# Gate, up and query/key matmuls as four matmuls of 32 weight columns each

## The edit

A new helper issues a matmul whose weights are 128 columns wide as four matmuls of 32 columns, each into the 32 partitions of the PSUM bank that its columns belong to, all with the same moving operand. The query/key product and the gate and up product go through it. The values, the order and the semaphores stay as they were.

```diff
+        def columns4(out_, w, moving, start, stop):
+
+            for c in range(4):
+                r = slice(32 * c, 32 * c + 32)
+                ins = pe.matmul(out_[r, :], w[:, r], moving, start=start, stop=stop)
+            return ins
...
-                ins = pe.matmul(out_[:, :], view(X0, NT * c + tt, [[16, 128]]), w, start=(p == 0), stop=ends)
+                ins = columns4(out_[:, :], view(X0, NT * c + tt, [[16, 128]]), w, p == 0, ends)
...
-                ins = pe.matmul(out_[:, :], wsgu[:, p, o:o + 128], hT_of(b, k)[:, p, :], start=(p == 0), stop=ends)
+                ins = columns4(out_[:, :], wsgu[:, p, o:o + 128], hT_of(b, k)[:, p, :], p == 0, ends)
```

## The computation

```python
def attn(x):                              # B, T, C, H, D = 4, 2048, 256, 16, 16
    q, k, v = x @ Wq.T + bq, x @ Wk.T + bk, x @ Wv.T + bv
    zq, zk = q @ Wproj.T, k @ Wproj.T     # one number per token and head
    # per head: ctx_i = sum_j max(0, 1 - |zq_i - zk_j| / bw) * v_j / T
    return ctx

def ffn(x):                               # 8192 tokens, E = 64 experts, top 8
    gu = x @ shared_gate_up_w             # 256 -> 2 * 512
    shared = silu(gu[:, :512]) * gu[:, 512:] @ shared_down_w
    shared = shared * sigmoid(x @ shared_gate_w)
    # the 8 best experts of each token, weighted, at most 128 tokens per expert
    return y + shared

x = x + layernorm(attn(layernorm(x)))
x = x + layernorm(ffn(layernorm(x)))
```

## Baseline

| | |
|---|---|
| median of three runs | 2266.43 us (2262.64 to 2271.38) |
| profiled execution: its time, its span | 2260.92 us, 2259.6 us |
| TensorE matmul busy | 2072.2 us, 92% |
| TensorE weight load busy | 776.3 us, 34% |
| VectorE busy | 1924.0 us, 85% |
| ScalarE busy | 1848.6 us, 82% |
| GpSimd busy | 1007.0 us, 45% |
| mean granted TensorE clock | 0.986 of full speed |
| chain that ended last | PE 60%, DVE 23%, DMA 5%, POOL 5%, issue 4%, ACT 2% |
| of it: L1005, L949, L912 | 31%, 9%, 6% |

### Its profile

The page is one execution under the profiler, slowest core; times in us unless marked ns, Lnnn a source line. Parts: engine busy times, 40 slices in busy tenths (PEclk is TensorE's granted clock), DMA queues, the critical chain, the costliest instruction groups (busy, mean ns, idle before and its releaser), DMA issues.

```text
span 2259.6 us, 33457 instructions
## 1 busy us (share of the span) xinstructions
PE 2072.2 (92%) x13040; PEld 776.3 (34%) x13040; DVE 1924.0 (85%) x2848; ACT 1848.6 (82%) x1236; POOL 1007.0 (45%) x478
## 2 busy tenths in 40 slices
PE   6889989988999999996899999968999999899967
PEld 4333233322322332221223332212323324577743
DVE  4798899797999999999999999999999997654427
ACT  3699999997999999999999999999899997122214
POOL 1111020030219458453285485433764664377757
PEclk9999999999999999999999999999999999999989
DMA  6425333514440302131202021312120204799989
GB/s 239 170 66 196 115 123 120 201 56 152 144 143 13 108 22 87 40 126 57 94 23 97 22 89 40 124 57 94 33 87 22 93 17 117 168 246 237 225 220 310
DMA packets 184547, 259.45 MB, mean 115 GB/s; under 512 B 22728, under 2 KB 162632, under 8 KB 176200
## 3 DMA queue, kind: packets, MB, share of 16 engines
q1 hardware_dynamic: 169904, 237.84, 31.9%
q0 software_dynamic: 12288, 18.88, 4.4%
q10 hardware_dynamic: 2200, 0.60, 0.1%
HBM read 187.25 MB, written 70.03 MB: 114 GB/s over the span
## 4 chain that ended last, share of the span: by engine, by line
PE 60%; DVE 23%; DMA 5%; POOL 5%; issue 4%; ACT 2%; SPq 1%; DVEq 0%; POOLq 0%; ACTq 0%
PE ps L1005 31%; DVE TB L1547 12%; PE ps L949 9%; PE ps L912 6%; PE ps L957 4%; DVE TB L1565 4%; DMA y_rows<-ZB 2%; DVE st L1278 2%; ACT TB L1219 2%; PE ps L894 1%; PE ps L1120 1%; PE ps L933 1%; PE ps L1097 1%; POOL rs L1713 1%; POOL y_rows L1865 1%
## 5 line engine op out<-in xcount | busy, mean ns | idle before, releaser
L1219 ACT ACTIVATE TB<-ZB,nzk 128x2048 f32<-128x2048 f32 x884 | 1690.5, 1992 | 127.0 <-PE ps L1005 81.4
L1005 PE MATMUL ps<-TB,V 128*32 128x512 f32 x8192 | 1040.7, 603 | 93.5 <-DVE TB L1547 83.7
L1547 DVE TENSOR_SCALAR TB<-TB 128x2048 f32<-128x2048 f32 x884 | 1049.8, 1222 | 49.2 <-ACT TB L1219 47.9
L1724 POOL TENSOR_TENSOR scr<-ebase,scr 128x256 f32<-128x256 f32 x12 | 514.0, 42836 | 0.0
L1005 PEld LDWEIGHTS ps<-TB,V 128*32 128x32 f32 x8192 | 198.0, 109 | 706.9 <-DVE TB L1547 345.0
L1565 DVE TENSOR_SCALAR TB<-ZB,held 128x2048 f32<-128x2048 f32 x280 | 364.4, 1339 | 0.0
L949 PE MATMUL ps<-XF,wsgu 128*128 128x512 f32 x512 | 274.8, 629 | 3.9 <-DVE Sq L1301 3.9
L1694 POOL TENSOR_SCALAR ve<-mv 128x4 f32<-128x4 f32 x44 | 56.6, 1286 | 416.8 <-DVE mv L1282 416.0
L1722 POOL TENSOR_TENSOR scr<-ebase,scr 128x4 f32<-128x4 f32 x12 | 47.1, 3927 | 367.8 <-DVE scr L1416 367.8
L1005 PE MATMUL ps<-TB,held 128*32 128x512 f32 x1120 | 149.3, 605 | 11.3 <-DVE TB L1565 11.3
L1251 ACT ACTIVATE ZB<-ps 128x128 f32<-128x128 f32 x64 | 17.7, 277 | 166.9 <-PE ps L1097 166.9
(11 more groups left out here) (202 smaller groups left out, 1771.3 us busy)
## 6 DMA issues: line engine op xcount, KB each, us to landing
ZB<-zq_rows SPq DMA_DIRECT2D x64, 1024.0 KB, 5.8
scr<-fused_w SPq DMA_DIRECT2D x32, 512.0 KB, 3.8
TB<-y_rows SPq DMA_DIRECT2D x24, 512.0 KB, 8.1
TB<-in_egu_w SPq DMA_DIRECT2D x44, 256.0 KB, 3.6
y_rows<-zero SPq DMA_DIRECT2D x20, 512.0 KB, 4.8
fused_w<-TB SPq DMA_DIRECT2D x4, 2048.0 KB, 13.7
scr<-fused_w SPq DMA_DIRECT2D x32, 256.0 KB, 2.7
XF<-in_x SPq DMA_DIRECT2D x24, 256.0 KB, 5.1
```

The source lines that it names most:

```text
L1005: ins = pe.matmul(ps[k][32 * c:32 * c + 32, :], w, tile(e)[:, 512 * c:512 * c + 512], start=(first_of[q, j] == e), stop=(last_of[q, j] == e))
L1219: act.activation(tile(e), zrow(head), ACT.Abs, bias=nzk[b][:, kb * H + g:kb * H + g + 1], scale=1.0).then_inc(s_abs, 1)
L1547: dve.tensor_scalar(tile(n), tile(n), 1.0, 1.0, ALU.min, ALU.subtract).then_inc(s_bump, 1)
L1724: pool.tensor_tensor(E4[:, :, 0:64], view(ebase[:, 0:1], 0, [[0, 4], [0, 64]]), E4[:, :, 0:64], ALU.pow).then_inc(s_ex, 1)
```

## On the chip

The kernel now needs 2.5% less time.

The changed kernel takes 2209.94 us (median of four runs, 2204.80 to 2215.78) against 2264.75 us before (median of four runs, 2262.64 to 2271.38): ratio 0.9754, 95% interval 0.9721 to 0.9787. It is 55 us faster; the forecast was 2230 us with a range of 2194 to 2257 us. The profiled execution took 2211.08 us.

The account below looks back on a forecast made before the run. TensorE was taken to set the pace wholly only from 1600 to 1750 us, with ScalarE's 72 us idle from 400 to 1750 us bounding the gain there; 2266 - 36 - 4 + 4 = 2230 us, range 2194 to 2257 us.

Parts of the forecast that it names:

- The price of a change of form: Among the bump steps: going into full width and out again costs TensorE about 0.3 us per gate or up visit.
- The four parts run side by side though they share one moving tile: At each visit among the steps: four parts overlap as a step's do, so the visit costs 0.88 us.
- the way to a slower time: At 288 visits: four matmuls run in turn, 2.6 us more each, near 3000 us; chance of over 0.5% slower 0.06.
- The query/key matmuls at the same price of 0.3 us, and 4 us for the 200 us ahead of 400 us: Among the steps: 96 query/key matmuls counted at 0.3 us each; the 200 us before 400 us may add 4 us.
- Half of the idle time of ScalarE comes back: From 400 to 1750 us: of at most 72 us that ScalarE idles, half, 36 us, is won.
- A change of form gained by each of the 32 gate and up units in the tail, at 0.3 us, of which 4 us lengthen the kernel: In the tail, among full-width matmuls: 10 us more TensorE work, 4 us counted, as data transfers set most of it.
- the size of the gain in the stream: In the bump-step stream: 36 us won from 400 to 1750 us plus 4 us from the 200 us ahead.

## Looking back

### Why the prediction was right, and where its sizes were off

The main cause of the measured outcome: a matmul of 128 weight columns between two bump steps, which are four matmuls of 32 columns each, made TensorE change its form twice, to full width and back, and the pair of such a matmul (a visit) and the step behind it took 0.34 us longer than two steps for each gate or up matmul and 0.44 us for each query/key matmul. With the 128 columns issued as four matmuls of 32 this is gone; the stream of bump steps ends 54.6 us sooner in the trace, and the kernel takes 2209.94 us instead of 2264.75 us.

- **The price of a change of form**, predicted at 0.3 us: right for gate and up. Visit and step took 2.05 us before and 1.71 us after, from start to start. With two matmuls of 64 columns in the place of four of 32 the pair took 2.01 us and the kernel 2253.83 us, so a split that does not match the steps brings little. And in the tail, the part of the kernel behind the last bump step, where the same matmuls stand among full-width ones, the four of 32 made TensorE slower: a stretch with one unit of two matmuls took 3.55 us instead of 3.26 us from start to start. So it is the likeness to the neighbours that pays and not the splitting. The 0.04 us that the two of 64 columns did save fits their narrower weight load (135 ns instead of 189 ns), which was not tried by itself. The Trainium skill, "TensorEngine Tiling (Array Packing)", section "Key Properties", says that changing the tiling mode drains TensorE. This trace agrees: across a change of form the weight path (TensorE's loading of weights) idled 0.84 us and began with the new weights when the old group was nearly done; within one form the loads came every 0.43 us, under the running matmuls.
- **The four parts run side by side though they share one moving tile**: right. They take 0.85 us together, and the way to a slower time (one after the other, near 3000 us) did not come.
- **The query/key matmuls at the same price of 0.3 us, and 4 us for the 200 us ahead of 400 us**: here the prediction was too small. A query/key pair had 2.16 us, 0.44 us above the 1.72 us of two steps, and its strided weights load in 304 ns instead of 189 ns, which fits the difference of 0.10 us but was not tried by itself. With this product alone changed the kernel took 2238.25 us, 27 us less, and 25.9 us of it were won before the first gate or up matmul. From 200 to 400 us alone ScalarE went from 190.5 to 199.4 us busy, 9 us against the 4 us that were counted. TensorE time was also worth more in this stage: 27 us came from 96 times 0.44 us, or 42 us, of its work.
- **Half of the idle time of ScalarE comes back**, 36 of 72 us from 400 to 1750 us: right in size. 33 us came back, down to 39 us. With the gate and up product alone changed the kernel took 2238.09 us, 27 us less, of 192 times 0.34 us, or 65 us, of TensorE work. The half itself was assumed, and that it came out is partly luck, as it stands for unlike stages: from 150 to 650 us, around the query/key matmuls, ScalarE's idle time fell from 36 to 9 us, three quarters of it, and from 800 to 1750 us from 39 to 25 us, little over a third. What limits the gain shows when TensorE work is taken away. With half of the gate and up matmuls left out of the kernel before, 30 us were won; with the same half left out of the changed kernel, nothing (2213.77 us). From 700 to 1750 us VectorE was busy 1025 to 1027 us and ScalarE 1022 to 1025 us of 1050 in all three kernels with less TensorE work. So these two engines set the pace there now, and the change took in all that TensorE time was worth in that stretch. Which of the two, or how they hold each other, no run told apart.
- **A change of form gained by each of the 32 gate and up units in the tail, at 0.3 us, of which 4 us lengthen the kernel**: the price was right, 0.29 us for a unit between full-width matmuls. The 4 us are not shown. The tail was 4.8 us longer in the trace, but it was 4.4 us longer, too, with the query/key product alone changed, which leaves the tail as it was; and with the tail put back to 128 columns the kernel took 2214.03 us, no less.

The step that missed is the size of the gain in the stream: 40 us were counted, 54.6 us came in the trace. ScalarE's idle time accounts for it stage by stage: 9 us less from 200 to 400 us where 4 us were counted, 33 us less from 400 to 1750 us where 36 us were counted, and 5 us less from 1750 us to the end of the stream (10.7 us before, 5.6 us after), a stage that the sum left out, though the stream lasted until 1889 us; the bump activations themselves were also busy 5 us less (1690.5 and 1685.3 us), for which no run shows a reason. Together this is some 52 of the 54.6 us. The direction and the mechanism held.

### What to carry to other kernels

When a full-width matmul is set among column-tiled ones, compare starts: if visit and neighbour together take longer than two of the neighbour's kind, issue the visitor in the neighbours' form (four matmuls of 32 columns into the four partition groups). Where its neighbours are of full width, leave it as it is: there the split form was the dearer one, by 0.29 us of TensorE time for a unit of two matmuls. Reckon the price from the pair, for each kind of visitor apart, and take as the bound of the gain the idle time of the engines that share the pace, stage by stage. To learn whether more of the same is worth doing, leave a part of the engine's work out: here 82 us less of TensorE work in the gate and up stage moved nothing, so the next gain in that stage must come from ScalarE and VectorE.

### What the runs showed of the hardware that was not expected

A product of 128 columns done as four matmuls of 32, all reading the same moving tile, costs TensorE the same as a step of its own kind: eight instructions of 592 ns each, with 0.85 us from the start of the first to the start of what follows. Between full-width matmuls the same form costs 0.29 us more for a unit of two such products than the full-width one does (3.55 and 3.26 us from start to start). Two matmuls of 64 columns next to steps of 32 columns pay nearly the whole change of form, 2.01 us for the pair against 2.05 us with 128 columns and 1.71 us with 32, so it is not only full width against tiled that counts. And weights read with a stride of 16 elements took 304 ns for 128 columns where packed ones took 189 ns. The weight path had idled 0.84 us ahead of either load, and the query/key pair was indeed 0.10 us dearer than the gate and up pair. That the stride is the reason was not tried alone.
